# Two expert layers around attention: the split of the second expert layer between routed and dense tiles

**Profiler page.** How to read it: one execution, slowest core, us unless ns; L and a number is a source line. 1 busy time by engine, 2 the same in 40 slices (tenths; PEclk the granted TensorE clock), 3 DMA queues, 4 the chain that set the end, 5 groups by cost and what they waited for, 6 DMA issues and landing times.

```text
span 566.8 us, 20954 instructions
## 1 busy us (share of the span) xinstructions
PE 481.1 (85%) x7918; PEld 389.2 (69%) x7918; DVE 442.7 (78%) x1005; ACT 381.6 (67%) x707; POOL 311.5 (55%) x360
## 2 busy tenths in 40 slices
PE   0579799977997788989898996878889999999994
PEld 0458699866985365666666665555658799889983
DVE  6789787644788878989898888838449686679997
ACT  4788587744775166767777774646777676578884
POOL 7777577722575255575756330537623740677772
PEclk9999899988999599999999998979999999999997
DMA  9997777548967003131313825221126554863332
GB/s 267 314 344 202 218 134 168 138 119 159 163 150 187 21 21 110 46 100 40 88 49 88 232 80 160 85 64 45 45 62 123 160 143 121 157 163 103 82 85 61
DMA packets 125951, 72.28 MB, mean 128 GB/s; under 512 B 51872, under 2 KB 118688, under 8 KB 125856
## 3 DMA queue, kind: packets, MB, share of 16 engines
q1 hardware_dynamic: 118944, 56.78, 38.7%
q0 software_dynamic: 6912, 14.17, 9.6%
HBM read 18.88 MB, written 34.87 MB: 95 GB/s over the span
## 4 chain that ended last, share of the span: by engine, by line
PE 41%; DVE 28%; issue 12%; POOL 7%; ACT 6%; DMA 5%; SPq 1%; DVEq 0%; POOLq 0%; ACTq 0%
DVE negmax L1467 10%; PE bank L1691 6%; PE bank L1693 6%; PE bank L1692 6%; DVE pt L1326 5%; PE bank L1947 4%; DVE X L1343 3%; PE bank L1828 3%; PE bank L1836 3%; PE bank L1830 3%; POOL yg L744 2%; PE bank L2013 2%; DMA qk_rows<-qksplit 1%; DVE X L1354 1%; POOL xn L792 1%
## 5 line engine op out<-in xcount | busy, mean ns | idle before, releaser
L744 POOL DMA_INDIRECT yg<-sorted_y,row x108 | 111.8, 1036 | 109.8 <-DMA sorted_y<-yb 38.8
L1080 ACT ACTIVATE pt<-bank 128x768 f32<-128x768 f32 x128 | 103.8, 811 | 74.2 <-PE bank L1990 71.6
L1467 DVE TENSOR_REDUCE negmax<-bank 128x6 f32<-128x768 f32 x128 | 121.8, 954 | 31.2 <-PE bank L1964 29.2
L730 POOL DMA_INDIRECT sorted_x<-xs,row x108 | 114.9, 1064 | 51.1 <-issue 24.1
L1334 DVE SCALAR_TENSOR_TENSOR pt<-bank,pt 128x512 f32<-128x512 f32 x122 | 84.0, 689 | 56.1 <-PE bank L1693 44.1
L945 ACT ACTIVATE pt<-bank 128x512 f32<-128x512 f32 x122 | 72.8, 597 | 29.1 <-PE bank L1693 27.4
L1326 DVE TENSOR_TENSOR pt<-pt 128x512 f16<-128x512 f32 x122 | 83.1, 681 | 0.2
L951 ACT ACTIVATE pt<-pt 128x512 f16<-128x512 f32 x122 | 76.2, 624 | 2.5 <-DVE pt L1334 2.5
L1947 PE MATMUL bank<-zc 63*64 63x128 f16 (+1 forms) x1024 | 48.6, 268 | 31.8 <-DVE negmax L1467 25.6
L1828 PE MATMUL bank<-w2h,pt 128*128 (+1 forms) x488 | 70.5, 221 | 2.3 <-ACT pt L951 1.8
L1830 PE MATMUL bank<-w2l,pt 128*128 (+1 forms) x488 | 70.0, 221 | 0.0
(11 more groups left out here) (184 smaller groups left out, 1298.3 us busy)
## 6 DMA issues: line engine op xcount, KB each, us to landing
sorted_y<-yb SPq DMA_DIRECT2D x82, 128.0 KB
sorted_x<-zeros SPq DMA_DIRECT2D x2, 2944.0 KB, 14.1
zc<-qk_rows SPq DMA_DIRECT2D x72, 64.0 KB
qk_rows<-qksplit SPq DMA_DIRECT2D x16, 256.0 KB
sorted_x<-zeros SPq DMA_DIRECT2D x1, 2432.0 KB, 13.3
sorted_x<-zeros SPq DMA_DIRECT2D x1, 2176.0 KB, 9.5
X<-x_in SPq DMA_DIRECT2D x8, 256.0 KB, 5.3
zc<-w_up SPq DMA_DIRECT2D x8, 256.0 KB, 5.4
```

What stands on the lines that cost most here:

```text
L730: ps.indirect_dma_start(out=sorted_x[s], out_offset=bass.IndirectOffsetOnAxis(ap=row[:, s, k, t:t + 1], axis=0), in_=xs[:, R0[s] + t, :], ...
L744: ps.indirect_dma_start(out=yg[:, a % D_YG, k, :], out_offset=None, in_=sorted_y[s], in_offset=bass.IndirectOffsetOnAxis(ap=row[:, s, k, t ...
L1080: s_.activation(pt[:, hg, (u % 2) * 768:(u % 2 + 1) * 768].rearrange("p (a n) -> p a n", a=2), bank[:, st_bank(b, u):st_bank(b, u) + 2, 0: ...
L1467: v_.tensor_reduce(negmax[:, q % 2, k], bank[:, b0:b0 + 2, 0:384].rearrange("p a (s k) -> p a s k", k=P), AX.X, ALU.max, negate=True).then ...
```

**Old kernel.**

- time, median of 3: 568.62 us
- profiled execution: time: 568.55 us
- profiled execution: span: 566.8 us
- PE busy: 481.1 us (85%)
- DVE busy: 442.7 us (78%)
- ACT busy: 381.6 us (67%)
- POOL busy: 311.5 us (55%)
- gathers (L744), both layers: 108, 111.8 us busy

**Task.**

```
x = x + 0.5 * ffn(layernorm(x))      # 8 experts, top 2, hidden 256
x = x + attn(layernorm(x))           # causal, 16 heads of 8
x = x + 0.5 * ffn(layernorm(x))      # same weights, routed anew
# x: (16, 256, 128) float32, 4096 tokens = 32 tiles of 128
# ffn:
probs = softmax(flat @ gate_w.T); weights, idx = top_k(probs, 2)
weights = weights / sum(weights)
y_e = (silu(flat @ w1_e.T) * (flat @ w3_e.T)) @ w2_e.T   # expert e
out = sum over the two chosen experts of weight * y_e
```

**Patch.** The last routed set grows from 10 to 12 tiles of tokens (17 to 19 units), the dense part shrinks from three blocks to two (24 to 16 units). The gathers are held by the unit count at one per half unit from the start of the last set (before: nine units for thirteen gathers, from two units later). The additions get a schedule of their own: five units for eight gathers, from six units into the last set, and those that fall behind the last unit run after it. The transposed loads of the last set begin three units later and catch up at two a unit. The stores of the output are split to match.

```diff
-RT = (12, 16, 16, 10)
+RT = (12, 16, 16, 12)
-D0 = (0, 26)
-DT = (4, 6)
+D0 = (0, 28)
+DT = (4, 4)
         def gather_unit(p, d):
-            return U_TILE[3] + 2 + 9 * d // 13 if p else U_TILE[1] + 2 + 7 * d // 10
+            return U_TILE[3] + d // 2 if p else U_TILE[1] + 2 + 7 * d // 10
+        def add_unit(d):
+            return U_TILE[3] + 6 + 5 * d // 8
...
-        assert gather_unit(1, len(GATHERS[1]) - 1) + LAG < U_END
+        assert gather_unit(1, len(GATHERS[1]) - 1) < U_END
...
-            experts([(s, i) for s in (2, 3) for i in range(NT[s])])
+            def last_set(s, i):
+                return NT[2] - 3 + i // 2 if s == 3 else -D_XT
+            experts([(s, i) for s in (2, 3) for i in range(NT[s])], first_loads=last_set)
...
-            for t in range(0, 12, TILES):
+            for t in range(0, 16, TILES):
                 routed_finished(2, t, TILES)
             dense_finished(0)
-            routed_finished(2, 12, TILES)
             routed_finished(3, 0, TILES)
+            routed_finished(3, 4, TILES)
             dense_finished(1)
-            routed_finished(3, 4, TILES)
-            routed_finished(3, 8, 2)
-            dense_finished(2)
-            sp.wait_ge(out_done, 16 * 10)
+            for t in (8, 10, 11):
+                routed_finished(3, t, 2 if t == 8 else 1)
+            sp.wait_ge(out_done, 16 * 11)
...
             def paced_adds(unit):
                 for d, (s, t, k) in enumerate(GATHERS[1]):
-                    if k == 1 and unit == gather_unit(1, d) + LAG:
+                    if k == 1 and unit == add_unit(d):
                         add(s, t)
...
             dense(1, paced_adds)
+            for unit in range(U_END, add_unit(len(GATHERS[1])) + 1):
+                paced_adds(unit)
```

**Estimate beforehand.** It took TensorE to bound the routed units and VectorE the dense ones: 12.9 us less from units, some 5.5 us given back behind the last unit, net about 7.4 us less. It predicted 561.2 us, range 557.0 to 566.0.

**Outcome.** Run time went up by 0.8%.

The changed kernel took 572.28 us (median of 19 runs, 568.15 to 577.16) beside 568.0 us for the kernel before on the same chips (19 runs, 563.12 to 571.9): a ratio of 1.008, 95% interval 1.0054 to 1.0106. It is slower by 0.8%, where 561.2 us and a gain were forecast. The profiled execution took 573.81 us, with a span of 572.0 us.

The account below looks back on a forecast made before the run.

Parts of the forecast that it names:

- Six units fewer, and a dense unit of 2.15 us: Second expert layer: 23, 19 and 16 units, six fewer; a dense unit at 1.53 + 0.8 x 0.78 = 2.15 us.
- The tail behind the last unit, 5.5 us: After the last dense unit: two gathers, a landing of 2 us and two additions, some 5.5 us given back.
- the first gather's start should hardly move: Start of the last set's gathers: it waited for the set before's store, not its unit, so hardly any shift.
- Two more routed units for 4.0 us: Last routed set, 19 units instead of 17: the two added units cost 4.0 us.
- The way to the other side: Longer last set's stores and loads collide with gathers, stalling TensorE twice, 5 us more; end 572 us; slower 0.05.
- a gain of 7.4 us: End of the second expert layer: 12.9 us less from units, some 5.5 us given back, net about 7.4 us less.

**Why the prediction was wrong.**

The main cause: the end of the changed kernel is set by GpSimd, which issues 56 gathers, one every 1.25 us at best and 1.39 us on average, and not by the expert units. The last gather started 7.2 us later than before (564.2 against 557.0 us), of which only some 3.2 us were covered. With eight more units taken out of the changed kernel and its gathers kept, it still took 571.39 us, against 572.28, although its units then ended at 539.0 us. With twelve gathers taken out and all units kept it took 567.89 us. (Against the kernel before on the same chip the ratios were 1.0061 without the units, 0.9998 without the gathers, and 1.008 for the changed kernel.) Trading two tiles of tokens from dense to routed saved six units, all of it on engines that were then no longer the last, and put four more gathers and four more scatters on the one that was.

- **Six units fewer, and a dense unit of 2.15 us: right.** Sixteen dense units at 2.15 us were to take 34.4 us behind the copy of the last routed result; they took 34.9 (520.0 to 554.87). The units themselves ended about 8 us earlier than before. What failed was taking their end for the kernel's end.
- **The tail behind the last unit, 5.5 us: this step failed.** It counted two gathers after the last unit, held by their buffers, a landing of 2 us and two additions (terms that add up to 4.6 us, not 5.5). Eight gathers were still to be issued, at 1.25 us each, and from the last dense addition to the last gathered one it took 12.7 us; the last one's rows landed after 2.50 us. With twelve gathers left out, so that GpSimd was no longer full, the same distance was 6.4 us: the picture of the tail was nearly right for a GpSimd with room to spare. Its capacity was never summed up. The gathers' 0.95 us was read as their cost, while the same line gave 52 gathers from 484.7 to 557.0 us, one per 1.42 us; at 1.25 us each they fill 65 of those 72 us. As an estimate: starting from 484.7 us, 55 intervals of 1.33 to 1.42 us, the range in the traces that keep all gathers, put the last gather at 558 to 563 us and the end of the additions, 3.3 us behind it, at 561 to 566, beside 563.5 before. That leaves a gain of some 2 us at most, not 7.4.
- **That the first gather's start should hardly move: this step failed too.** It started 3.2 us later, 3.9 counted from the start of the layer. The cause is again GpSimd: 24 scatters instead of 20, the last at 466.2 us instead of 461.5, for which SyncE's queue waited 5.3 us instead of 2.9, with the stores that the first gather needs behind it. With the last four scatters left out, that wait was gone, the first gather came 4.9 us sooner after the start of the layer, and the kernel took 568.75 us. The stream of gathers that starts late ends late. How much of the time the scatters cost is not settled: the last addition came 7.1 us sooner in that one trace, but the ratio to the kernel before fell only from 1.008 to 1.006, and the intervals overlap.
- **Two more routed units for 4.0 us: mis-sized.** ScalarE's copy of the last routed result came 7.8 us later, 512.2 to 520.0. From the first copy of the layer to the last it took 93.3 us instead of 84.8, and 87.5 us with the last four scatters left out: so most of the excess came from that wait and the stalls behind it.
- **The way to the other side named 572 us; that it lies close to what was measured is luck, as its mechanism was another.** It saw TensorE stalled twice by collisions of stores, loads and earlier gathers, which were taken to share queues; the profile has the gathers in a DMA queue of their own (q0) beside that of loads and stores (q1). TensorE's time was not what counted at the end, as the run with eight units less shows, and the new paces of gathers and additions put alone into the kernel before gave 566.78 us against 567.17, no difference.

In the terms of the forecast, from the last addition at 563.5 us: a gain of 7.4 us was expected; the routed units cost 3.8 us more than assumed, the dense ones 0.5 us and the tail 7.2 us, so the last addition came 4.1 us later instead (567.55 us), and the stores behind it took 1.1 us longer.

The same 5.2 us between the spans of the two traces (566.8 to 572.0), told by the stream of gathers: the layer began 0.7 us earlier, the first gather came 3.9 us later in it, the stream took 4.0 us longer (four more gathers), the last addition followed the last gather's start 3.2 us sooner (3.3 instead of 6.5), since no dense unit was left behind it, and the last stores took 1.1 us longer. Each term is rounded.

Nothing shows the new order of the loads to be part of the loss. Alone in the kernel before it gave 564.86 us against 566.27 (ratio 0.9951, 0.9914 to 0.9988), and with it taken out the changed kernel took 575.32 us in four widely spread runs, no better. If the parts add up, the new split by itself costs about 1.3% (1.008 against 0.9951 times 0.9995); that kernel was not run.

The Trainium skill describes such a state. Its page "Perfetto Trace Analysis", section "What 'DMA-bound' means", lists as one kind the queue of the issuing engine being solid with DMA slices, which it calls descriptor generation and not data movement. The trace agrees in so far as GpSimd's gathers stand 0.30 us apart while the 16 DMA engines are busy 22 to 42% of the time from 530 to 560 us; what GpSimd does in the 0.94 us no run here shows. On the same page of the Trainium skill, "DMA Instruction — SWDGE (GPSIMD)" says that the profiled end of such an instruction is not the arrival of its data; here the last gather is 0.94 us long in the profile, and its data came 2.50 us after its start.

**What to carry to other kernels.**

Before work is moved from one kind to another, sum up for every engine what the new kind puts on it, also for the one with the lowest busy share. Multiply the count of its DMA issues by the interval from start to start (here 1.25 us at least), not by the busy time of one (0.94 us). If units are saved but the helper stream that ran beside them grows, look at the distance between the ends of the two: here the stream had only some 3.2 us of cover, and the end of the units came about 8 us earlier while the end of the stream came 7 us later. An engine early in the chain (the scatters) can cost a second time, through a queue that issues in order and holds stores behind a waiting load.

**What the runs showed that was not expected.**

- GpSimd's full rate of gathers of 128 rows of 512 bytes is 8 in 10 us, and the profile then shows no more than 7.87 us busy: each is 0.94 us, and 0.30 us called issue. Now and then one takes up to 1.45 us, so streams without long waits ran at 1.33 to 1.39 us.
- SyncE is nearly as full in the routed part: a transposed load takes 1.20 us of its queue and a store 0.57, so one pair is issued per 1.86 us, with now and then a load of 2.0 to 2.7 us, against a unit of 1.98 us. That this is why a wait of a few microseconds in it was not made up again is likely, but not shown.
- Loading the last set later, and two tiles at a time, made the kernel before faster by half a per cent. In its trace SyncE no longer waits for scatters (2.9 us before), so no store of a result stands behind such a load, and ScalarE's wait for the stores fell from 11.6 to 1.6 us. That this is the whole reason is not shown.
